# TensorE takes the groups of every second tile in reverse order, and the mean's product through the weights becomes four products

## The chip, the cores and the metric

The kernel runs on one core of a Trainium2 chip. The metric is the device time of one execution in microseconds (us). The figure to beat is the median of three runs of the kernel before, 1464.11 us.

## What is computed

```python
def reference(x, merge_w, merge_b):          # x: 16 x 192 x 128 x 128, float32
    v = group_norm(x, G=32, eps=1e-5)        # mean and variance of 6 channels x 128 x 128, per image
    edges = depthwise_conv3x3(v, [[0,-1,0],[-1,4,-1],[0,-1,0]], padding=1)
    y = conv1x1(v + edges, merge_w)          # 192 -> 192 channels
    return x + y + merge_b
```

Per image, that is a normalisation over groups of six channels, a five-point stencil with 5 in the middle and -1 beside it, a matrix product over 192 channels, a bias, and the input added.

## The kernel before

**Layout.** The 192 channels don't fit in 128 partitions. So an image is cut into an upper and a lower half of 64 rows, and three "streams" lie side by side in each row of the buffer: stream 0 has channels 0 to 127 of the upper half, stream 1 the same channels of the lower half, and stream 2 channels 128 to 191, of the upper half in partitions 0 to 63 and of the lower half in partitions 64 to 127. Channels 0 to 127 are called A here, channels 128 to 191 are called B. All data is float32.

**Tiles.** An image is eight chunks of 8 rows (index g over the whole program, 128 in all). A chunk is two tiles of 4 rows, 512 pixels per stream (index p, 256 in all; h = p % 2 says which of the two, j = p % 16 is the place in the image).

**TensorE, `mix(p)`.** A tile's result is built in three banks of PSUM (`top` for stream 0, `bottom` for stream 1, `both` for stream 2) on top of the input, which ScalarE has copied there. There are four groups of products, and each uses the array in another cut:

- A to A (L497, L498): two products on the whole array, 128 rows by 128 columns;
- B to B (L500, twice): two products on quarters of the array, 64 by 64. On the other two quarters run two products (L442, `sum_top`) that sum a tile of the next image for its statistics;
- B to A (L506, L507): two products side by side on 64 rows by 128 columns;
- A to B (L509, L510): two products side by side on 128 rows by 64 columns.

A float32 product stands in the trace as two instructions. After the tiles j = 1, 4, 8 and 12, `sum_bottom` (L450) adds four products on 128 by 32 columns for the next image's sums. In tile j = 13, between B to B and B to A, stands `group_averages` (L461 to L471), six products one or two columns wide that average the next image's sums over its groups. It waits for VectorE's reduction of these sums (L271). Ahead of tile j = 0 stands `mean_through_weights` (L477 to L481), five products one column wide; their result goes into the bias.

**VectorE.** For each chunk it makes the neighbour sums and the stencil in three long operations (L386, L396, L403), the last of which releases the mix of the chunk. Behind the last chunk of an image it reduces the next image's sums (`reduce_sums`, L269, L271). At the first chunk of an image it works out mean and variance, the inverse deviation and the scaled weights, corrects the borders for the mean, and waits in `total_bias` (L349) for `mean_through_weights`. The buffer of z has two chunks: L396 of chunk g waits until the mix of chunk g-2 is over.

**ScalarE.** Per tile, in program order: `evacuate(p)`, which waits for `mixed_a` and moves streams 0 and 1 with the bias back (L227), then waits for `mixed_b` and moves stream 2 (L230); `seed(p + 2)`, which copies the input of a later tile to the freed banks (L218); the store after each second tile; and a share of the next image's sums of squares (L201 to L207). Behind tile j = 13 it also takes the square root for the deviation (L240).

The engines run their own instruction streams in the order written out, and meet by semaphores alone.

Of the kernel before, what the change touches and what calls it, by code (L numbers as in the profile page):

```python
# [10 lines left out]
ACT = mybir.ActivationFunctionType  # L11
# [3 lines left out]
B, C, H, W = 16, 192, 128, 128  # L15
# [4 lines left out]
P = 128  # L20
CA = 128
CB = C - CA
# [21 lines left out]
SEL = 32  # L44
SEL_TOP = 64
MIX = C + CA + P
CONST_W, CONST_SA, CONST_AA, CONST_BA, CONST_SAB, CONST_AB, CONST_BB = (
    slice(0, MIX), *(slice(MIX + P * n, MIX + P * (n + 1)) for n in range(6)))
CONST_SEL = slice(MIX + 6 * P, MIX + 6 * P + SEL)
CONST_SEL_TOP = slice(MIX + 6 * P, MIX + 6 * P + SEL_TOP)  # L50
CONST_BIAS = slice(MIX + 6 * P + SEL_TOP, MIX + 6 * P + SEL_TOP + 2)
CONSTS = MIX + 6 * P + SEL_TOP + 2

# [12 lines left out]
def top_steps(p):  # L66

    img, j = divmod(p, 2 * SUBS)
    steps = (0, 1) if j == 14 else (2,) if j == 15 else (j + 3,) if j < 13 else ()
    return [(img + (2 if j > 13 else 1), k) for k in steps if img + (2 if j > 13 else 1) < B]  # L70


def conv_preact_kernel(nc: bass.Bass, x, consts, out):
    with ExitStack() as ctx:
# [14 lines left out]
        const = sb("const", [P, CONSTS])  # L89
# [97 lines left out]
        def _(act):  # L187
# [32 lines left out]
            def evacuate(p):  # L220
                g, h = divmod(p, 2)
                img, s = divmod(g, SUBS)
                rows = data(img, SUB * s + PAIR * h, PAIR)
                act.wait_ge(mixed_a, p + 1)
                if p % (2 * SUBS) == 0:
                    act.wait_ge(bias_ready, img + 1)
                act.activation(rows[:, 0:2], ps[:, p % 2, 0:2, :].rearrange("p t (r c) -> p t r c", c=W),  # L227
                               ACT.Identity, bias=bias[:, img % 2, 0:1])
                act.wait_ge(mixed_b, p + 1)
                act.activation(rows[:, 2], ps[:, p % 2, 2, :].rearrange("p (r c) -> p r c", c=W),  # L230
                               ACT.Identity, bias=bias[:, img % 2, 1:2]).then_inc(evacuated, 1)

            def store(g):
                img, s = divmod(g, SUBS)
# [31 lines left out]
        def _(dve):  # L266
# [19 lines left out]
            def scales(img):  # L286
                dve.wait_ge(std_ready, img + 1)
                dve.reciprocal(rstd0, std).then_inc(step, 1)
                dve.wait_ge(step, 4 * img + 1)
                for n in range(2):  # L290
                    r = rstd0[:, n:n + 1]
                    op = dve.scalar_tensor_tensor(out=newton[:, n:n + 1], in0=r, scalar=r, in1=neg_var[:, n:n + 1],
                                                  op0=ALU.mult, op1=ALU.mult)
                op.then_inc(step, 1)
                dve.wait_ge(step, 4 * img + 2)
                dve.tensor_scalar(newton_factor, newton, 0.5, 1.5, ALU.mult, ALU.add).then_inc(step, 1)
                dve.wait_ge(step, 4 * img + 3)
# [5 lines left out]
                dve.tensor_scalar(w[:, C:MIX], const[:, C:MIX], rstd[:, 1:2], None,  # L303
                                  ALU.mult).then_inc(weights_ready, 1)

            def mean_of(*shape):
# [126 lines left out]
        def _(pe):  # L433
# [40 lines left out]
            def mean_through_weights(img):  # L474
                pe.wait_ge(mean_rstd_ready, img + 1)
                m_a, m_b = mean_rstd[:, 0:1], mean_rstd[:, 1:2]
                pe.matmul(bias_sums[:, 0:1], const[:, 0:CA], m_a, start=True, stop=False)  # L477
                pe.matmul(bias_sums[:, 0:1], const[0:CB, C:C + CA], m_b[0:CB, :], start=False, stop=True)  # L478
                pe.matmul(bias_sums[:, 1:2], const[:, C + CA:MIX], m_b, start=True, stop=False)  # L479
                pe.matmul(bias_sums[0:CB, 1:2], const[:, CA:C], m_a, start=False, stop=True)  # L480
                pe.matmul(bias_sums[CB:P, 1:2], const[:, CA:C], m_a, start=False,  # L481
                          stop=True).then_inc(bias_sums_ready, 1)

            def mix(p):
# [12 lines left out]
                pe.matmul(top, w_aa, zt[:, 0], start=False, stop=False, skip_group_check=True)  # L497
                pe.matmul(bottom, w_aa, zt[:, 1], start=False, stop=False, skip_group_check=True)  # L498
                for part, n in ((slice(0, CB), 0), (slice(CB, P), CB)):
                    pe.matmul(both[part, :], w_bb[part, n:n + CB], zt[part, 2], start=False, stop=False,  # L500
                              skip_group_check=True)
                for image_and_step in top_steps(p):
                    sum_top(*image_and_step)
                if j == 13 and img + 1 < B:
                    group_averages(img + 1)
                pe.matmul(top, w_ba[0:CB, :], zt[0:CB, 2], start=False, stop=True, skip_group_check=True)  # L506
                pe.matmul(bottom, w_ba[CB:P, :], zt[CB:P, 2], start=False, stop=True,  # L507
                          skip_group_check=True).then_inc(mixed_a, 1)
                pe.matmul(both[0:CB, :], w_ab, zt[:, 0], start=False, stop=True, skip_group_check=True)  # L509
                pe.matmul(both[CB:P, :], w_ab, zt[:, 1], start=False, stop=True,  # L510
                          skip_group_check=True).then_inc(mixed_b, 1)

            landed(pe, 0)
            pe.wait_ge(consts_loaded, 16)
# [21 lines left out]
def constants(w, b):  # L536
# [10 lines left out]
    w_lhst = np.zeros((P, MIX), np.float32)  # L547
    w_lhst[:, 0:C] = w[0:CA, :]
    for half in range(2):
        part = slice(half * CB, (half + 1) * CB)  # L550
        w_lhst[part, C:C + CA] = w[CA:C, 0:CA]
        w_lhst[part, C + CA + half * CB:C + CA + (half + 1) * CB] = w[CA:C, CA:C]
# [46 lines left out]
```

## Time and profile before

| what | value |
|---|---|
| median of three runs (1464.0, 1464.11, 1466.64) | 1464.11 us |
| profiled execution, its own time | 1466.0 us |
| span of the profiled execution | 1464.2 us |
| TensorE busy | 1436.7 us, 98% |
| VectorE busy | 1386.5 us, 95% |
| ScalarE busy | 1313.3 us, 90% |
| mean granted TensorE clock | 0.994 |

The three busy shares are those of overlapping engines; which of them sets the time is read from the waits and from the rows in order of time. The span is 1.8 us shorter than the profiled execution's own time, which is 1.9 us over the median.

### The profile page before, as it was taken

Reading aid. Unit: us, or ns where it says so; the run is one execution under the profiler, and the core shown is the slowest. Engines: PE = TensorE matmul, PEld = TensorE weight load, DVE = VectorE, ACT = ScalarE, POOL = GpSimd, SP = SyncE. Lnnn points to the kernel's source line nnn. Section 1 sums busy time; section 2 is a strip of 40 time slices with the busy share of each in tenths; the row PEclk is TensorE's granted clock in tenths of the full one; section 3 lists DMA queues with packets and bytes.
Section 4 is the critical chain, followed back from the end, with each engine's and each line's share of the span. In section 5 each row is a group of like instructions: output and inputs, shape, how many; then the busy total and the mean of one; then the engine's idle time right before and its main releaser. Section 6 shows DMA issues by size and latency. Waiting matters only on the chain.

```text
span 1464.2 us, 15696 instructions
## 1 busy us (share of the span) xinstructions
PE 1436.7 (98%) x5996; PEld 416.8 (28%) x5996; DVE 1386.5 (95%) x807; ACT 1313.3 (90%) x1538; POOL 0.2 (0%) x4
## 2 busy tenths in 40 slices
PE   6799999999999999999999999999999999999998
PEld 2223222232222323222232222323223232222322
DVE  2899999999999999999999999999999999999995
ACT  6799999999999899999999999899998999999664
POOL 0000000000000000000000000000000000000000
PEclk9899999999999999999999999999999999999999
DMA  9677787777778777777777778777777777875334
GB/s 399 253 298 293 284 318 278 301 287 309 291 269 322 294 295 296 295 296 289 310 280 303 305 271 317 296 282 298 303 294 286 310 274 292 314 283 231 165 137 175
DMA packets 39386, 417.00 MB, mean 285 GB/s; under 512 B 4368, under 2 KB 4368, under 8 KB 6544
## 3 DMA queue, kind: packets, MB, share of 16 engines
q1 hardware_dynamic: 20880, 211.53, 39.4%
q10 hardware_dynamic: 18432, 204.48, 33.2%
q8 instruction: 47, 0.77, 0.2%
q14 instruction: 27, 0.22, 0.0%
HBM read 211.52 MB, written 204.47 MB: 284 GB/s over the span
## 4 chain that ended last, share of the span: by engine, by line
PE 92%; DVE 4%; DMA 2%; issue 1%; SPq 0%; ACT 0%; DVEq 0%
PE ps L497 18%; PE ps L506 18%; PE ps L500 17%; PE ps L509 17%; PE ps L498 14%; PE xsum L450 4%; DMA edges<-x_dram 2%; DVE z L396 2%; DVE q L386 2%; PE xsum L442 1%; DVE z L403 0%; PE small L461 0%; PE small L477 0%; PE small L479 0%; PE small L478 0%
## 5 line engine op out<-in xcount | busy, mean ns | idle before, releaser
L396 DVE TENSOR_TENSOR z<-q 128x3104 f32<-128x3104 f32 x128 | 434.2, 3392 | 4.0
L403 DVE SCALAR_TENSOR_TENSOR z<-ring,z 128x3104 f32<-128x3104 f32 x128 | 434.1, 3391 | 3.8
L386 DVE TENSOR_TENSOR q<-ring 128x3112 f32<-128x3112 f32 (+1 forms) x128 | 424.7, 3318 | 0.3
L218 ACT COPY ps<-ring 128x1536 f32<-128x1536 f32 x256 | 374.0, 1461 | 22.8 <-ACT ring L230 0.7
L227 ACT ACTIVATE ring<-ps,bias 128x1024 f32<-128x1024 f32 x256 | 284.9, 1113 | 104.1 <-PE ps L507 104.1
L497 PE MATMUL ps<-z,wts 128*128 128x512 f32 x512 | 291.3, 650 | 4.1 <-DVE z L324 3.3
L507 PE MATMUL ps<-z,wts 64*128 64x512 f32 x512 | 289.6, 644 | 0.0
L506 PE MATMUL ps<-z,wts 64*128 64x512 f32 x512 | 289.6, 644 | 0.0
L500 PE MATMUL ps<-z,wts 64*64 64x512 f32 x1024 | 277.7, 618 | 0.0
L509 PE MATMUL ps<-z,wts 128*64 128x512 f32 x512 | 276.7, 621 | 0.0
L510 PE MATMUL ps<-z,wts 128*64 128x512 f32 x512 | 276.1, 620 | 0.0
L442 PE MATMUL xsum<-ring,const 64*64 64x512 f32 x1024 | 273.0, 618 | 0.0
L498 PE MATMUL ps<-z,wts 128*128 128x512 f32 x512 | 263.2, 595 | 0.0
L201 ACT ACTIVATE unused<-ring 128x2048 uint8<-128x2048 f32 x128 | 246.9, 1929 | 11.3 <-DMA ring<-x_dram 11.3
L230 ACT ACTIVATE ring<-ps,bias 128x512 f32<-128x512 f32 x256 | 174.2, 680 | 0.0
L204 ACT ACTIVATE unused<-ring 128x1024 uint8<-128x1024 f32 x128 | 136.0, 1062 | 0.0
L497 PEld LDWEIGHTS ps<-z,wts 128*128 128x128 f32 x512 | 76.4, 188 | 202.6 <-issue 168.8
L498 PEld LDWEIGHTS ps<-z,wts 128*128 128x128 f32 x512 | 96.4, 188 | 126.3 <-issue 126.3
L506 PEld LDWEIGHTS ps<-z,wts 64*128 64x128 f32 x512 | 75.4, 185 | 197.9 <-issue 197.6
L207 ACT ACTIVATE unused<-ring 128x1024 uint8<-128x1024 f32 x120 | 126.4, 1053 | 0.0
L500 PEld LDWEIGHTS ps<-z,wts 64*64 64x64 f32 x1024 | 49.7, 131 | 196.2 <-issue 196.2
L509 PEld LDWEIGHTS ps<-z,wts 128*64 128x64 f32 x512 | 49.0, 135 | 196.2 <-issue 196.2
(64 smaller groups left out, 579.6 us busy)
## 6 DMA issues: line engine op xcount, KB each, us to landing
ring<-x_dram SPq DMA_DIRECT2D x128, 1560.0 KB, 6.5
out_dram<-ring ACTq DMA_DIRECT2D x128, 1560.0 KB, 5.8
edges<-x_dram SPq DMA_DIRECT2D x16, 390.0 KB, 7.2
const<-consts_dram SPq DMA_DIRECT2D x1, 641.0 KB, 10.7
```

The lines of the kernel that those rows point to most:

```text
L218: act.copy(ps[:, p % 2, :, :].rearrange("p t (r c) -> p t r c", c=W), rows).then_inc(seeded, 1)
L227: act.activation(rows[:, 0:2], ps[:, p % 2, 0:2, :].rearrange("p t (r c) -> p t r c", c=W), ACT.Identity, bias=bias[:, img % 2, 0:1])
L386: dve.tensor_tensor(q_rows(s, 1, whole)[:, :, 1:ROW], rows_of(img, r, whole)[:, :, 1:ROW], rows_of(img, r + 1, whole)[:, :, 0:ROW - 1], AL ...
L396: dve.tensor_tensor(z[:, g % 2, :, 1:ROW - 1], q_rows(s, 0, SUB)[:, :, 1:ROW - 1], q_rows(s, 1, SUB)[:, :, 2:ROW], ALU.add).then_inc(s_rea ...
L403: dve.scalar_tensor_tensor(out=zs, in0=rows_of(img, SUB * s, SUB)[:, :, 1:ROW - 1], scalar=5.0, in1=zs, op0=ALU.mult, op1=ALU.subtract).th ...
L442: pe.matmul(xsum[other, :], const[part, CONST_SEL_TOP], xt[part, 0], start=k == 0, stop=False, skip_group_check=True)
L497: pe.matmul(top, w_aa, zt[:, 0], start=False, stop=False, skip_group_check=True)
L498: pe.matmul(bottom, w_aa, zt[:, 1], start=False, stop=False, skip_group_check=True)
L500: pe.matmul(both[part, :], w_bb[part, n:n + CB], zt[part, 2], start=False, stop=False, skip_group_check=True)
L506: pe.matmul(top, w_ba[0:CB, :], zt[0:CB, 2], start=False, stop=True, skip_group_check=True)
L507: pe.matmul(bottom, w_ba[CB:P, :], zt[CB:P, 2], start=False, stop=True, skip_group_check=True).then_inc(mixed_a, 1)
L509: pe.matmul(both[0:CB, :], w_ab, zt[:, 0], start=False, stop=True, skip_group_check=True)
```

## The change

In tiles with h = 0 nothing moves. In tiles with h = 1 the order of the groups is turned round: A to B, B to A, B to B with the sums of the next image, `group_averages` where j = 13, and A to A last. So `mixed_b` is raised ahead of `mixed_a` there, and ScalarE's evacuation takes stream 2 first and streams 0 and 1 last. VectorE's wait for a free buffer of z goes over to `mixed_a`, which is the one raised last now.

`mean_through_weights` has four products instead of five: the constants hold the block of weights from A to B twice side by side (64 columns more), so that one product with 128 columns fills both halves of the partitions. The three products on the whole array come first, the one on 64 rows last.

```diff
+                def evacuate_a():
+                    act.wait_ge(mixed_a, p + 1)
...
+                if h == 0:
+                    evacuate_a()
+                    evacuate_b().then_inc(evacuated, 1)
+                else:
+                    evacuate_b()
+                    evacuate_a().then_inc(evacuated, 1)
...
                 if g > 1:
-                    dve.wait_ge(mixed_b, 2 * (g - 1))
+                    dve.wait_ge(mixed_a, 2 * (g - 1))
...
-                pe.matmul(bias_sums[:, 0:1], const[:, 0:CA], m_a, start=True, stop=False)
-                pe.matmul(bias_sums[:, 0:1], const[0:CB, C:C + CA], m_b[0:CB, :], start=False, stop=True)
-                pe.matmul(bias_sums[:, 1:2], const[:, C + CA:MIX], m_b, start=True, stop=False)
-                pe.matmul(bias_sums[0:CB, 1:2], const[:, CA:C], m_a, start=False, stop=True)
-                pe.matmul(bias_sums[CB:P, 1:2], const[:, CA:C], m_a, start=False,
+                pe.matmul(bias_sums[:, 1:2], const[:, CA:CA + P], m_a, start=True, stop=False)
+                pe.matmul(bias_sums[:, 1:2], const[:, C + CB + CA:CONST_MIX], m_b, start=False, stop=True)
+                pe.matmul(bias_sums[:, 0:1], const[:, 0:CA], m_a, start=True, stop=False)
+                pe.matmul(bias_sums[:, 0:1], const[0:CB, C + CB:C + CB + CA], m_b[0:CB, :], start=False,
                           stop=True).then_inc(bias_sums_ready, 1)
...
+                if h == 0:
+                    whole_of_a()
+                    b_to_b()
+                    for image_and_step in top_steps(p):
+                        sum_top(*image_and_step)
+                    b_to_a().then_inc(mixed_a, 1)
+                    a_to_b().then_inc(mixed_b, 1)
+                else:
+                    a_to_b()
+                    b_to_a()
+                    b_to_b().then_inc(mixed_b, 1)
+                    for image_and_step in top_steps(p):
+                        sum_top(*image_and_step)
+                    if j == 13 and img + 1 < B:
+                        group_averages(img + 1)
+                    whole_of_a().then_inc(mixed_a, 1)
```

`whole_of_a`, `b_to_b`, `b_to_a` and `a_to_b` hold the products of L497/L498, L500, L506/L507 and L509/L510 as they were; `evacuate_a` and `evacuate_b` those of L227 and L230.

On TensorE, behind the last product of `group_averages` in tile j = 13 and on into tile j = 14 of the first image, there stood before:

```order
L471 MATMUL small<-sums,const 128x1
L506 MATMUL ps<-z,wts 128x512
L507 MATMUL ps<-z,wts 128x512
L509 MATMUL ps<-z,wts 64x512
L510 MATMUL ps<-z,wts 64x512
L497 MATMUL ps<-z,wts 128x512
L498 MATMUL ps<-z,wts 128x512
L500 MATMUL ps<-z,wts 64x512 x2
L442 MATMUL xsum<-ring,const 64x512 x4
L506 MATMUL ps<-z,wts 128x512
L507 MATMUL ps<-z,wts 128x512
L509 MATMUL ps<-z,wts 64x512
```

At the same place there stands now (L485 is the last product of `group_averages`, L512/L513 A to A, L517 B to B, L456 the sums, L522/L523 B to A, L527/L528 A to B):

```order
L485 MATMUL small<-sums,const 128x1
L512 MATMUL ps<-z,wts 128x512
L513 MATMUL ps<-z,wts 128x512
L512 MATMUL ps<-z,wts 128x512
L513 MATMUL ps<-z,wts 128x512
L517 MATMUL ps<-z,wts 64x512 x2
L456 MATMUL xsum<-ring,const 64x512 x4
L522 MATMUL ps<-z,wts 128x512
L523 MATMUL ps<-z,wts 128x512
L527 MATMUL ps<-z,wts 64x512
L528 MATMUL ps<-z,wts 64x512
L527 MATMUL ps<-z,wts 64x512
```

Two products are left of tile 13 behind the averages instead of four, since the other two stand ahead of them now; A to A of tile 13 meets A to A of tile 14, and A to B of tile 14 meets A to B of tile 15.

On TensorE around `mean_through_weights` of the second image, there stood before:

```order
L509 MATMUL ps<-z,wts 64x512
L510 MATMUL ps<-z,wts 64x512
L477 MATMUL small<-pairs,const 128x1
L478 MATMUL small<-pairs,const 128x1
L479 MATMUL small<-pairs,const 128x1
L480 MATMUL small<-pairs,const 64x1
L481 MATMUL small<-pairs,const 64x1
L497 MATMUL ps<-z,wts 128x512
```

and now (L491 to L494 are the four products):

```order
L512 MATMUL ps<-z,wts 128x512
L513 MATMUL ps<-z,wts 128x512
L491 MATMUL small<-pairs,const 128x1
L492 MATMUL small<-pairs,const 128x1
L493 MATMUL small<-pairs,const 128x1
L494 MATMUL small<-pairs,const 128x1
L512 MATMUL ps<-z,wts 128x512
```

The small products stand between products on the whole array on both sides, and one of them is gone.

## Rows read from the trace of the kernel before

**Rows 1.** Page, head: span, busy time by engine, granted clock in 40 slices.

```profile
span 1464.2 us, 15696 instructions
PE 1436.7 (98%) x5996; PEld 416.8 (28%) x5996; DVE 1386.5 (95%) x807; ACT 1313.3 (90%) x1538; POOL 0.2 (0%) x4
...
PEclk9899999999999999999999999999999999999999
```

**Rows 2.** Waits: engine, line, waited for: total us, times, longest us.

```profile
DVE bias L349 <- PE small L481: 17.5, 15, 1.7
...
PEld small L461 <- DVE sums L271: 15.7, 15, 4.2
```

**Rows 3.** First product of the averages (L461): shortest/median/longest ns, first and last start us.

```profile
L461 PE MATMUL small<-sums,const x32: 250/272/371, 41.7 to 1361.3; 128*128 128x2 f32 x32
```

**Rows 4.** VectorE in order of time, one image: start us, us, line [idle before].

```profile
1096.22 0.68 DVE L271 TENSOR_REDUCE sums<-xsum 128x1 f32<-128x512 f32 x1
...
1112.73 0.16 DVE L349 TENSOR_TENSOR bias<-const,small 128x2 f32<-128x2 f32 x1 [1.19 <-PE small L481]
```

**Rows 5.** TensorE in order of time, same image: start us, us, line, array rows*columns.

```profile
1097.01 0.38 PE L461 MATMUL small<-sums,const 128*128 128x2 f32 x2
...
1098.15 0.36 PE L471 MATMUL small<-sums,const 128*128 128x1 f32 x2
1098.44 0.70 PE L506 MATMUL ps<-z,wts 64*128 64x512 f32 x1
...
1099.51 0.65 PE L509 MATMUL ps<-z,wts 128*64 128x512 f32 x1
...
1100.53 1.13 PE L497 MATMUL ps<-z,wts 128*128 128x512 f32 x2
...
1102.45 0.65 PE L500 MATMUL ps<-z,wts 64*64 64x512 f32 x2
...
1104.35 0.70 PE L506 MATMUL ps<-z,wts 64*128 64x512 f32 x1
...
1106.43 1.14 PE L497 MATMUL ps<-z,wts 128*128 128x512 f32 x2
...
1111.47 0.38 PE L477 MATMUL small<-pairs,const 128*128 128x1 f32 x2
1111.78 0.38 PE L478 MATMUL small<-pairs,const 64*128 64x1 f32 x2
...
1112.49 0.20 PE L481 MATMUL small<-pairs,const 128*64 128x1 f32 x1
```

**Rows 6.** Weight loads (PEld) beside the products (PE), same image.

```profile
1101.07 0.19 PEld L498 LDWEIGHTS ps<-z,wts 128*128 128x128 f32 x1 [0.25 <-issue]
...
1101.50 1.02 PE L498 MATMUL ps<-z,wts 128*128 128x512 f32 x2
1101.50 0.19 PEld L498 LDWEIGHTS ps<-z,wts 128*128 128x128 f32 x1 [0.25 <-issue]
```

**Rows 7.** Stretches of the first image: length, busy by engine, granted clock, DMA.

```profile
40.50:47.30 6.80, 5.63 (x20) 3.61 (x22) 3.85 (x9) 1.97 (x3) 0.00 (x0) 0.50 1.00 426
47.30:50.70 3.40, 2.26 (x14) 1.09 (x12) 3.26 (x10) 3.40 (x4) 0.00 (x0) 1.00 1.02 429
50.70:57.60 6.90, 3.65 (x8) 1.40 (x8) 6.78 (x10) 5.65 (x10) 0.00 (x0) 0.51 0.56 231
```

**Rows 8.** TensorE in order of time around these stretches.

```profile
37.32 1.07 PE L450 MATMUL xsum<-ring,const 128*32 128x512 f32 x8
41.67 0.58 PE L461 MATMUL small<-sums,const 128*128 128x2 f32 x2 [3.27 <-DVE sums L271]
...
49.70 0.38 PE L477 MATMUL small<-pairs,const 128*128 128x1 f32 x2 [1.14 <-DVE pairs L300]
```

**Rows 9.** Page, costliest groups: the two evacuations (total us, mean ns, idle before).

```profile
L227 ACT ACTIVATE ring<-ps,bias 128x1024 f32<-128x1024 f32 x256 | 284.9, 1113 | 104.1 <-PE ps L507 104.1
...
L230 ACT ACTIVATE ring<-ps,bias 128x512 f32<-128x512 f32 x256 | 174.2, 680 | 0.0
```

More of the change, by code:

```diff
@@ L46 @@
 MIX = C + CA + P
[L47 to L52, printed above, removed]
+CONST_MIX = MIX + CB
+CONST_SA, CONST_AA, CONST_BA, CONST_SAB, CONST_AB, CONST_BB = (
+    slice(CONST_MIX + P * n, CONST_MIX + P * (n + 1)) for n in range(6))
+SELECTIONS = CONST_MIX + 6 * P
+CONST_SEL = slice(SELECTIONS, SELECTIONS + SEL)
+CONST_SEL_TOP = slice(SELECTIONS, SELECTIONS + SEL_TOP)
+CONST_BIAS = slice(SELECTIONS + SEL_TOP, SELECTIONS + SEL_TOP + 2)
+CONSTS = SELECTIONS + SEL_TOP + 2
 STEPS = 2 * SUBS
@@ L223, in evacuate, with evacuate_b @@
                 rows = data(img, SUB * s + PAIR * h, PAIR)
-                act.wait_ge(mixed_a, p + 1)
                 if p % (2 * SUBS) == 0:
                     act.wait_ge(bias_ready, img + 1)
[L227 to L231, printed above, removed]
+                def evacuate_a():
+                    act.wait_ge(mixed_a, p + 1)
+                    return act.activation(rows[:, 0:2], ps[:, p % 2, 0:2, :].rearrange("p t (r c) -> p t r c", c=W),
+                                          ACT.Identity, bias=bias[:, img % 2, 0:1])
+                def evacuate_b():
+                    act.wait_ge(mixed_b, p + 1)
+                    return act.activation(rows[:, 2], ps[:, p % 2, 2, :].rearrange("p (r c) -> p r c", c=W),
+                                          ACT.Identity, bias=bias[:, img % 2, 1:2])
+                if h == 0:
[4 more added lines that the diff above has]
+                    evacuate_a().then_inc(evacuated, 1)
             def store(g):
@@ L302, in scales @@
                 dve.tensor_scalar(w[:, 0:C], const[:, 0:C], rstd[:, 0:1], None, ALU.mult)
-                dve.tensor_scalar(w[:, C:MIX], const[:, C:MIX], rstd[:, 1:2], None,
+                dve.tensor_scalar(w[:, C:MIX], const[:, C + CB:CONST_MIX], rstd[:, 1:2], None,
                                   ALU.mult).then_inc(weights_ready, 1)
@@ L496, in mix @@
                 pe.wait_ge(seeded, p + 1)
[L497 to L511, printed above, removed]
+                def whole_of_a():
+                    pe.matmul(top, w_aa, zt[:, 0], start=False, stop=h == 1, skip_group_check=True)
+                    return pe.matmul(bottom, w_aa, zt[:, 1], start=False, stop=h == 1, skip_group_check=True)
@@ new lines, in b_to_b, with b_to_a @@
+                def b_to_b():
+                    for part, n in ((slice(0, CB), 0), (slice(CB, P), CB)):
+                        op = pe.matmul(both[part, :], w_bb[part, n:n + CB], zt[part, 2], start=False, stop=h == 1,
+                                       skip_group_check=True)
+                    return op
+                def b_to_a():
+                    pe.matmul(top, w_ba[0:CB, :], zt[0:CB, 2], start=False, stop=h == 0, skip_group_check=True)
+                    return pe.matmul(bottom, w_ba[CB:P, :], zt[CB:P, 2], start=False, stop=h == 0,
+                                     skip_group_check=True)
@@ new lines, in a_to_b @@
+                def a_to_b():
+                    pe.matmul(both[0:CB, :], w_ab, zt[:, 0], start=False, stop=h == 0, skip_group_check=True)
+                    return pe.matmul(both[CB:P, :], w_ab, zt[:, 1], start=False, stop=h == 0, skip_group_check=True)
+                if h == 0:
[14 more added lines that the diff above has]
+                    whole_of_a().then_inc(mixed_a, 1)
@@ L546, in constants @@
     sel = np.where(ga[:, None] == np.arange(SEL_TOP)[None, :], np.float32(1.0), np.float32(0.0))
-    w_lhst = np.zeros((P, MIX), np.float32)
+    w_lhst = np.zeros((P, CONST_MIX), np.float32)
     w_lhst[:, 0:C] = w[0:CA, :]
+    w_lhst[:, C:C + CB] = w[0:CA, CA:C]
+    from_b = C + CB
     for half in range(2):
         part = slice(half * CB, (half + 1) * CB)
-        w_lhst[part, C:C + CA] = w[CA:C, 0:CA]
-        w_lhst[part, C + CA + half * CB:C + CA + (half + 1) * CB] = w[CA:C, CA:C]
+        w_lhst[part, from_b:from_b + CA] = w[CA:C, 0:CA]
+        w_lhst[part, from_b + CA + half * CB:from_b + CA + (half + 1) * CB] = w[CA:C, CA:C]
     bias_cols = np.stack([b[0:CA], np.concatenate([b[CA:C], b[CA:C]])], axis=1)
```

## Prediction

> **What bounds the kernel now.** I read the head of the page first: TensorE is busy 98% of the span, VectorE 95%, and the clock is full but for the ends [rows 1]. Two engines so close to the span mean that either may be the limit, so the waits decide. TensorE does not idle in a middle image: what waits for VectorE at L461 is its weight load [rows 2], while the product itself follows its predecessor at once. VectorE has one wait worth naming, L349 in `total_bias` for the last product of `mean_through_weights`: 17.5 us over 15 images, 1.2 us in a usual one [rows 2, 4]. All its other work is back to back. So TensorE sets the pace, one image every (1361.3 - 41.7) / 15 = 88.0 us [rows 3], and VectorE is only 1.2 us per image behind it. Whatever TensorE saves, no more than 17.5 us can come of it.
>
> There is also a loop through both engines. VectorE ends the sums at 1096.22 + 0.68 = 1096.90, TensorE starts the averages at 1097.01, 0.11 later, and its last mean product ends at 1112.49 + 0.20 = 1112.69, when VectorE goes on at L349 [rows 4, 5]. From there VectorE has 88.0 - 15.7 - 0.1 = 72.2 us of own work to the next sums. The stretch of TensorE from L461 to the end of L481, 15.7 us, is thus on the path whichever engine has slack elsewhere.
>
> **What a change of array cut costs.** In a run of equal cuts the two weight loads of L498 stand 0.43 us apart (1101.07 and 1101.50), each at the start of the product ahead of its own; 0.43 is the step from one instruction to the next, 0.86 that of a product [rows 6]. The pair that opens a cut of 128 columns lasts 1.13 instead of 1.02 (L497), since its second weights were not loaded ahead: 0.11 us [rows 5, 6]. From the last L498 (1101.50 + 0.43 = 1101.93) to L500 at 1102.45 it is 0.52, or 0.09 over the step [rows 5, 6]. A change into 128 columns costs 0.09 + 0.11 = 0.20. A to B takes 1100.53 - 1099.51 = 1.02 with 0.86 of streaming, so a change into 64 columns costs about 0.15 [rows 5].
>
> **What the change does on TensorE.** Two tiles had eight such changes of cut, four of each kind: 1.4 us. Now A to B meets A to B and A to A meets A to A: six remain, 1.05 us, 0.34 less. That is 8 x 0.34 = 2.7 us per image. `sum_bottom` stands on the seam after j = 1, 4, 8 and 12 and takes 0.2 + 3 x 0.15 = 0.6 of it back; the averages now lead into A to A without a change of cut (0.2 gained). It leaves 2.2 to 2.3 us per image. If TensorE were alone that would be 16 x 2.2 = 35 us, but the cap above holds.
>
> **The stretch on the path.** Before, A to A took 1.92 (1100.53 to 1102.45), B to B with two sums 1.90, B to A 1.07, A to B 1.02, and tile 15 as a whole 5.04 (1106.43 to 1111.47), of which B to B with one sum is the remaining 1.03 [rows 5]. A seam with no change of cut takes 0.11 from the group behind it (0.05 with 64 columns) and 0.09 from the one ahead. So now, from L461 on: the averages 1.36 (1.43 before, whose last step went into another cut); A to A of tile 13, 1.73; A to A of tile 14 with weights ahead, 1.82; B to B and sums 1.90; B to A 1.06; A to B 0.92; A to B of tile 15, 0.95; B to A 1.06; B to B 1.03; A to A 1.83; four small products. Before, these small products stood 0.31 apart because each had another cut, and took 1112.69 - 1111.47 = 1.22 in all; now two steps are like those of the averages (0.22), one is 0.31, and the last product lasts 0.38: 1.15 [rows 5]. The sum is 14.8 against 15.7, 0.9 us less. TensorE also stands ready ahead of L461 now, so the 0.11 us between the sums and it may shrink a little. VectorE's wait at L349 falls from 1.2 to between 0.2 and 0.3, I take 0.2, in 13 images and to nothing in the first and last of the 15: 17.5 - 2.6 = 14.9 us gained.
>
> **Small terms.** The last evacuation is that of streams 0 and 1 (1113 ns) instead of stream 2 (680 ns) [rows 9]: 0.43 more, less 0.14 of seam and some 0.05 of queueing, so +0.2. The constants are 32 KB longer, at 426 GB/s [rows 7] 0.1 us. On ScalarE the later evacuation of an odd tile is hidden by the 104 us in which it waited for TensorE [rows 9]; without that cover it would be 0.43 us for each of 128 tiles, 55 us. Sum of all this: -14.6 us.
>
> **The clock, which I take to decide.** Up to now TensorE had no pause at L461. Now it saves 2.25 us per image, the period shrinks by about 1.0, and the other 1.25 us it stands ahead of L461, for it can't average before VectorE has reduced. Right behind come 1.4 us of products one or two columns wide. Together that is 2.6 us without a 512-column product in every image, against 1.4 before. The first image shows what such pauses do. At 40.5 the granted clock fell from 2.4 to 1.2 GHz; TensorE had stood since 37.32 + 1.07 = 38.4, that is 2.1 us [rows 7, 8]. At 50.7 it fell again, after 1.14 us of idleness and 1.0 us of small mean products, 2.1 us together [rows 7, 8]. The averages alone (1.4 us) never brought it down in 15 images [rows 1]. A pause of 2.6 us is on the side of the two that did. Price: the level held at least 3.4 us each time (47.3 to 50.7; the low stretches were 6.8 long but for the most part without dense work in the first half) [rows 7]. I take 3.4 us at half speed, 1.7 us lost, since dense work follows the pause at once; 6.8 us or 3.4 lost is the upper bound, nothing the lower. It would lie just behind L461, on the path, so VectorE's wait at L349 becomes 0.2 + 1.7 = 1.9. I take 14 of the 15 images: 14 x 1.7 = 23.8, less 0.6 that the last image's slack covers: +23.2.
>
> The Trainium skill states in "TensorE: Matmul & The Clock Gate", Part 1, that "the default state is throttled, and activity releases the throttle", so a pause that the trace doesn't have now may cost clock when it appears. By the rows alone it is 23.2 us; with the gate left out the sum is the 14.6 us gain.
>
> **Sum.** 1466.0 - 14.6 + 23.2 = 1474.6 us for an execution like the profiled one; that one was 1.9 us over the median of the runs shown, so 1472.6, and I say 1472.5.
>
> **Rivals.**
>
> *The clock holds (24%).* For it: only two falls are on record, both near the start while chunks were still arriving. Against: both came after pauses shorter than the new one. Time 1464.1 - 14.6 = 1449.5, with VectorE's whole wait gone 1464.1 - 17.5 + 0.3 = 1446.9 at best. It decides from the count: 14.6 / 1.7 = 8 or 9 images with a fall bring the time back to that of before; fewer make the kernel faster.
>
> *About half of the images fall (8%).* Then gain and loss cancel: 1461 to 1467, no change.
>
> *Weights are not loaded ahead across the seams (5%).* The loads of A to A of tile 14 and A to B of tile 15 would start with their first product, so the stretch keeps 0.11 + 0.11 + 0.05: 15.1. The wait at L349 is then 0.5, the gain 17.5 - 13 x 0.5 - 0.3 = 10.7; TensorE saves only some 1.3 us per image, the pause is 0.6 + 1.4 = 2.0, and the clock may hold: 1453.4. Against it: L498's weights load at 1101.07 and 1101.50, each 0.43 us ahead of the product that uses them and beside one on the same rows [rows 6].
>
> The Trainium skill, in the same page's Part 3, "What overlaps and what doesn't", says that a weight load overlaps a running product only when it is for other rows of the array. By that rule this rival would be the case. The trace disagrees for L498, whose load and predecessor both use all 128 rows.
>
> *The low clock lasts longer (7%).* With 6.8 us at half speed in each of ten or more images: 1464.1 - 14.6 + 10 x 3.4 = 1483 and above.
>
> **How the numbers follow.** The forecast has 56%; its own range is 1466 to 1479 (10 falls to 15, some of them longer). Runs of this kernel spread by 0.18%, so 0.2% or 2.9 us is about what tells a change from none. Slower: 0.56 + 0.07, less 0.02 for its lower edge, 0.61. Same: 0.08. Faster: 0.24 + 0.05 + 0.02 = 0.31. To hold 8 in 10 the range must reach from the case of a full clock to the forecast's upper edge: 1448 to 1479.
>
> **What the next profile would show.** Right: L349 waits about 1.9 us in most images; TensorE stands some 1.2 us ahead of the averages; the granted clock is at half for some 3.4 us behind them, mean clock near 0.97; pairs of A to A instructions after A to A last 1.02 and not 1.13. Wrong: a clock of 0.99 and a wait at L349 of 0.2 (then 1449.5); no pause ahead of the averages, which would say that TensorE lost its gain elsewhere, at z or at ScalarE's seeds; VectorE's long operations longer than 3.4 us.

## The result, and the profile after

The changed kernel took 1476.03 us (median of 4 executions, 1473.04 to 1476.43) against 1465.11 us of the kernel before; the ratio of the means is 1.0069, with a 95% interval of 1.0052 to 1.0087. It is slower, by between 0.5 and 0.9%. The prediction said 1472.5 us, 0.57% over the median then known.

First the head of the page after: span, busy times, granted clock.

```profile
span 1471.3 us, 15632 instructions
...
PE 1425.9 (97%) x5964; PEld 436.1 (30%) x5964; DVE 1387.7 (94%) x807; ACT 1316.6 (89%) x1538; POOL 0.2 (0%) x4
...
PEclk9899999999999999999999999999999999999999
```

TensorE is busy 10.8 us less than before and the span is 7.1 us longer [rows 1]. The row of the clock looks as it did: a slice is 37 us long and can't show a few microseconds. The mean over the execution does: 0.979 for the profiled execution (1473.04 us), 0.977 for the other three (1475.65 to 1476.43), 0.994 before.

The waits of the kernel after (engine, line, waited for: total us, times, longest). L363 is what L349 was, L475 what L461 was.

```profile
PE small L475 <- DVE sums L285: 19.7, 16, 3.1
DVE bias L363 <- PE small L494: 17.1, 15, 1.6
...
DVE z L410 <- PE ps L513: 6.1, 13, 0.7
```

The first row is new: TensorE itself now stands ahead of the averages. Before, only its weight load did [rows 2], save for the averages at the start of the kernel. Those at the start make up 3.1 us of the row; the other 15 stand in a tile j = 13 each, and below they are counted in order of time, the first to the fifteenth. VectorE's wait for the mean products is as long in total as it was, and a wait at L410 has been added.

The same stretch of TensorE twice, in order of time (start us, us, line, array). First the pause ahead of the first averages of the 15, and from the second averages on:

```profile
127.49 0.27 PE L475 MATMUL small<-sums,const 128*128 128x2 f32 x1 [0.31 <-DVE sums L285]
...
214.64 0.38 PE L475 MATMUL small<-sums,const 128*128 128x2 f32 x2 [1.21 <-DVE sums L285]
...
216.00 1.11 PE L512 MATMUL ps<-z,wts 128*128 128x512 f32 x2
216.95 1.02 PE L513 MATMUL ps<-z,wts 128*128 128x512 f32 x2
217.38 0.19 PEld L512 LDWEIGHTS ps<-z,wts 128*128 128x128 f32 x1 [0.24 <-issue]
217.82 1.03 PE L512 MATMUL ps<-z,wts 128*128 128x512 f32 x2
...
222.60 0.65 PE L527 MATMUL ps<-z,wts 128*64 128x512 f32 x1
223.09 0.59 PE L527 MATMUL ps<-z,wts 128*64 128x512 f32 x1
223.52 0.59 PE L527 MATMUL ps<-z,wts 128*64 128x512 f32 x1
223.95 0.59 PE L527 MATMUL ps<-z,wts 128*64 128x512 f32 x1
...
228.42 0.28 PE L491 MATMUL small<-pairs,const 128*128 128x1 f32 x2
...
229.07 0.38 PE L494 MATMUL small<-pairs,const 64*128 64x1 f32 x2
```

and from the thirteenth on:

```profile
1189.60 0.38 PE L475 MATMUL small<-sums,const 128*128 128x2 f32 x2 [1.14 <-DVE sums L285]
...
1190.95 1.88 PE L512 MATMUL ps<-z,wts 128*128 128x512 f32 x2
1192.63 1.92 PE L513 MATMUL ps<-z,wts 128*128 128x512 f32 x2
1194.34 1.14 PE L512 MATMUL ps<-z,wts 128*128 128x512 f32 x2
...
1205.70 0.38 PE L494 MATMUL small<-pairs,const 64*128 64x1 f32 x2
```

The pause in brackets, 1.21 and 1.14 us, is there both times. In the first, the stretch takes 229.07 + 0.38 - 214.64 = 14.81 us, where it took 15.7 [rows 5]. The pair L512 in tile 14 lasts 1.03; its first weights were loaded ahead, at 217.38, during L513 of tile 13; and the A to B instructions of tiles 14 and 15 follow each other at 0.43 across the seam (223.09 to 223.52). In the second, the pairs behind the averages last 1.9 us instead of 1.1 and 1.0, and the stretch 16.48. The stretches of time with the granted clock (the column behind POOL's: 1.00 is 2.4 GHz, 0.50 is 1.2) say why:

```profile
1186.20:1189.60 3.40, 2.26 (x11) 0.50 (x9) 3.40 (x4) 3.31 (x3) 0.00 (x0) 1.00 0.23 95
1189.60:1191.10 1.50, 1.50 (x13) 1.50 (x14) 1.50 (x2) 1.18 (x3) 0.00 (x0) 1.00 0.96 233
1191.15:1194.55 3.40, 3.40 (x5) 1.34 (x5) 2.82 (x6) 0.00 (x0) 0.00 (x0) 0.50 0.85 360
1194.60:1206.10 11.50, 11.50 (x53) 4.06 (x52) 9.97 (x17) 11.24 (x14) 0.00 (x0) 1.00 0.71 269
```

TensorE stood 1.1 us, then ran its 1.4 us of narrow products, and the clock was at 1.2 GHz for the 3.4 us behind. Such a stretch is called a low stretch from here on. In this execution one follows the third averages and all later ones, 13 of 15. The first and second have none. TensorE stood only 0.31 us ahead of the first, but 1.21 us ahead of the second, as long as ahead of any later one. VectorE in the same image:

```profile
1194.65 3.39 DVE L410 TENSOR_TENSOR z<-q 128x3104 f32<-128x3104 f32 x1 [0.61 <-PE ps L513]
...
1206.12 0.16 DVE L363 TENSOR_TENSOR bias<-const,small 128x2 f32<-128x2 f32 x1 [1.25 <-PE small L494]
```

It waits twice, 1.86 us together, where it waited 1.19 before [rows 4].

### The profile page after: what moved, and what is told of

It is laid out like the page before. It is cut to its first block, busy times and chain, and to the rows that moved or that the text cites. A ratio compares the mean times of both kernels' runs of the same rounds, so it can differ in the third digit from the quotient of the medians.

```text
span 1471.3 us, 15632 instructions
## 1 busy us (share of the span) xinstructions
PE 1425.9 (97%) x5964; PEld 436.1 (30%) x5964; DVE 1387.7 (94%) x807; ACT 1316.6 (89%) x1538; POOL 0.2 (0%) x4
## 4 chain that ended last, share of the span: by engine, by line
DVE 47%; PE 29%; issue 21%; DMA 2%; SPq 0%; DVEq 0%; ACT 0%
DVE z L410 22%; DVE q L400 21%; PE ps L512 6%; PE ps L513 6%; PE ps L522 5%; PE ps L517 5%; PE ps L527 4%; DMA edges<-x_dram 2%; DVE z L417 1%; PE xsum L456 1%; DVE q L398 1%; DVE sums L285 1%; PE small L475 0%; PE small L494 0%; SPq L164 0%
## 5 line engine op out<-in xcount | busy, mean ns | idle before, releaser
L410 DVE TENSOR_TENSOR z<-q 128x3104 f32<-128x3104 f32 x128 | 434.2, 3392 | 10.0 <-PE ps L513 6.1
L512 PE MATMUL ps<-z,wts 128*128 128x512 f32 x512 | 294.2, 656 | 5.3 <-DVE z L338 3.4
L522 PE MATMUL ps<-z,wts 64*128 64x512 f32 x512 | 289.6, 644 | 0.0
L523 PE MATMUL ps<-z,wts 64*128 64x512 f32 x512 | 289.6, 644 | 0.0
L517 PE MATMUL ps<-z,wts 64*64 64x512 f32 x1024 | 277.7, 618 | 0.0
L513 PE MATMUL ps<-z,wts 128*128 128x512 f32 x512 | 274.9, 619 | 0.0
L456 PE MATMUL xsum<-ring,const 64*64 64x512 f32 x1024 | 273.2, 618 | 0.0
L527 PE MATMUL ps<-z,wts 128*64 128x512 f32 x512 | 258.9, 612 | 0.0
L528 PE MATMUL ps<-z,wts 128*64 128x512 f32 x512 | 258.5, 611 | 0.0
L513 PEld LDWEIGHTS ps<-z,wts 128*128 128x128 f32 x512 | 100.3, 196 | 133.4 <-issue 133.4
L522 PEld LDWEIGHTS ps<-z,wts 64*128 64x128 f32 x512 | 75.4, 184 | 209.8 <-issue 209.8
L512 PEld LDWEIGHTS ps<-z,wts 128*128 128x128 f32 x512 | 86.2, 196 | 170.4 <-issue 129.9
L527 PEld LDWEIGHTS ps<-z,wts 128*64 128x64 f32 x512 | 55.3, 134 | 184.9 <-issue 184.9
L517 PEld LDWEIGHTS ps<-z,wts 64*64 64x64 f32 x1024 | 49.8, 131 | 196.7 <-issue 196.7
## 6 DMA issues: line engine op xcount, KB each, us to landing
const<-consts_dram SPq DMA_DIRECT2D x1, 673.0 KB, 10.8
```

The lines of the kernel that those rows point to most:

```text
L456: pe.matmul(xsum[other, :], const[part, CONST_SEL_TOP], xt[part, 0], start=k == 0, stop=False, skip_group_check=True)
L512: pe.matmul(top, w_aa, zt[:, 0], start=False, stop=h == 1, skip_group_check=True)
L513: return pe.matmul(bottom, w_aa, zt[:, 1], start=False, stop=h == 1, skip_group_check=True)
L517: op = pe.matmul(both[part, :], w_bb[part, n:n + CB], zt[part, 2], start=False, stop=h == 1, skip_group_check=True)
L523: return pe.matmul(bottom, w_ba[CB:P, :], zt[CB:P, 2], start=False, stop=h == 0, skip_group_check=True)
L527: pe.matmul(both[0:CB, :], w_ab, zt[:, 0], start=False, stop=h == 0, skip_group_check=True)
```

## The experiments

### The pause filled

One more product in tile j = 13, whose result nobody reads, wide in one kernel and narrow in the other.

```diff
                     if j == 13 and img + 1 < B:
+                        for _ in range(1):
+                            pe.matmul(small[:, 8:512], const[:, 0:CA], const[:, 0:504], start=True, stop=True,
+                                      skip_group_check=True)  # fill_narrow: small[:, 8:10], const[:, 0:2]
                         group_averages(img + 1)
```

> The changed kernel with one more product in every tile j = 13, ahead of the wait for the sums: 504 columns on the whole array into a part of a bank that nobody reads. It takes about 0.85 us, less than the 1.14 to 1.21 us in which TensorE stands ahead of the averages. Theory (the low clock behind the pause is what makes the change slow): with the pause filled the granted clock holds, L363 waits about 0.2 us, the time is 1451 us, 1.0% below the kernel before. Rival (the loss is the new order itself, a seam or an eviction that comes late, and the clock is a bystander): 1473 to 1477 us as the changed kernel, or longer by what the product adds.

> The control to the filled pause: the same added product at the same place, 2 columns wide instead of 504. Theory (clock): a product of 2 columns does not count as work, the clock falls as in the changed kernel, 1473 to 1477 us, mean clock 0.977 to 0.979. Rival (any instruction in the pause, or the shift of the order, keeps the clock or cures the wait): about 1451 us.

Measured: 1451.83 us with the wide product (ratio to the kernel before 0.9904, interval 0.9891 to 0.9918) and 1475.75 us with the narrow one (1.0068, 1.0053 to 1.0083). Mean clock of the profiled executions 0.994 against 0.978; the first has no low stretch behind the averages, the second has one behind each of the 15. The waits of VectorE with the wide product:

```profile
DVE bias L363 <- PE small L494: 3.4, 14, 0.4
```

and with the narrow one:

```profile
DVE bias L363 <- PE small L494: 17.4, 15, 1.4
```

The two kernels have the same instructions in the same order and differ in the columns of one product per image. The one that does more is 24 us faster. So the loss is not in the order, the seams or the evictions; it is the clock behind the pause. And the sum without it was right: 1451 us was expected.

The narrow kernel shows one thing more. TensorE around its first averages, and the clock behind them:

```profile
126.00 0.38 PE L545 MATMUL small<-const 128*128 128x2 f32 x2
126.53 0.38 PE L475 MATMUL small<-sums,const 128*128 128x2 f32 x2
...
127.89 1.62 PE L512 MATMUL ps<-z,wts 128*128 128x512 f32 x2
...
128.40:131.70 3.30, 3.30 (x5) 1.35 (x4) 2.88 (x7) 0.51 (x2) 0.00 (x0) 0.50 0.80 323
```

Here TensorE stood 0.15 us (126.38 to 126.53), and from the start of the added product to the next wide one it is 1.9 us. A low stretch followed all the same, while in the changed kernel none followed the second averages, with 2.6 us (1.21 and 1.36) between wide products. So the length of this gap does not decide by itself.

### The parts apart

The order with the old five mean products on the new constants (the diff below), and, the other way round, the kernel before with the four mean products and the constants of the change and nothing else of it:

```diff
# order_only, against the changed kernel
-                pe.matmul(bias_sums[:, 1:2], const[:, CA:CA + P], m_a, start=True, stop=False)
-                pe.matmul(bias_sums[:, 1:2], const[:, C + CB + CA:CONST_MIX], m_b, start=False, stop=True)
                 pe.matmul(bias_sums[:, 0:1], const[:, 0:CA], m_a, start=True, stop=False)
-                pe.matmul(bias_sums[:, 0:1], const[0:CB, C + CB:C + CB + CA], m_b[0:CB, :], start=False,
+                pe.matmul(bias_sums[:, 0:1], const[0:CB, C + CB:C + CB + CA], m_b[0:CB, :], start=False, stop=True)
+                pe.matmul(bias_sums[:, 1:2], const[:, C + CB + CA:CONST_MIX], m_b, start=True, stop=False)
+                pe.matmul(bias_sums[0:CB, 1:2], const[:, CA:C], m_a, start=False, stop=True)
+                pe.matmul(bias_sums[CB:P, 1:2], const[:, CA:C], m_a, start=False,
                           stop=True).then_inc(bias_sums_ready, 1)
```

> The changed kernel with the mean's five products as before (constants of the changed one). Theory: the pause and the clock's fall come from the order alone; five products end 0.1 to 0.2 us later than four, 15 times on the path, 1476 + 2 = 1478 us. Rival (the fall needs both parts): 1452 to 1456 us.

> The kernel before with the mean's product in four products and the wider constants, the order of all tiles as before. Theory: the last product ends 0.09 us sooner per image, on the engine that sets the pace and on the path; no pause appears; 15 x 0.09 = 1.4 us, so 1463 to 1465 us, same within 0.2%. Rival (the four products are what brings the pause or the clock's fall): 1470 us or more.

Measured: the order alone 1477.81 us (ratio 1.0085, 1.0068 to 1.0102) at a clock of 0.977; the mean alone 1464.76 us against 1465.84 (0.9991, 0.9982 to 1.0000) at 0.995. Both as expected: the order carries the loss, and the four products are worth about 1 us, at the edge of what these runs can tell. The profile of the order alone has a low stretch behind each of the 15 averages, and one of them, the sixth, is twice as long as the rest:

```profile
571.45:578.20 6.75, 6.75 (x12) 3.20 (x12) 5.54 (x7) 2.35 (x3) 0.00 (x0) 0.50 0.58 239
```

So the length that the prediction kept as its upper bound occurs, once in the 15.

### Needed work in the pause instead of added work

The averages of tile j = 13 behind its A to A products, or between the two:

```diff
# averages_last
-                    if j == 13 and img + 1 < B:
-                        group_averages(img + 1)
                     whole_of_a().then_inc(mixed_a, 1)
+                    if j == 13 and img + 1 < B:
+                        group_averages(img + 1)
```

> The changed kernel with the averages of tile j = 13 behind its A to A products instead of ahead of them. Theory: 1.8 us of needed products fill the pause of 1.15 us, the averages start some 0.7 us behind the sums, and 1.73 us of products have left the stretch between averages and mean products. It ends at 0.7 + 13.1 = 13.8 us behind the sums, before VectorE gets to L363 (14.6 us), so no wait is left there: VectorE is the bound, period 86.9 us, clock 0.99, 1465.1 - 17.5 + 0.3 = 1448 us. Rival (the order alone is what costs): 1473 us or more. Third possibility: TensorE's slack of about 1 us per image now lies at its waits for z and brings the clock down there, 1455 to 1475.

> The changed kernel with the averages of tile j = 13 between its two A to A products. One product (1.0 us with the change of cut) fills the pause to about 0.2 us; the stretch from averages to mean products loses 0.86 us and ends at 14.0 us behind the sums, still before VectorE comes to L363. Theory: VectorE is the bound as with both products ahead, clock 0.99, 1445 to 1448 us; TensorE's slack lies elsewhere. Rival (one product's time is not enough against the clock's fall): 1455 us or more.

Measured: 1445.6 us with both ahead (ratio 0.9862, 0.9849 to 0.9876) and 1445.48 us with one ahead (0.9861, 0.9846 to 0.9876). These are the fastest kernels of this study, 1.4% under the kernel before and 2.1% under the changed one. With both ahead TensorE, in order of time, has no gap at the averages:

```profile
1166.31 1.13 PE L512 MATMUL ps<-z,wts 128*128 128x512 f32 x2
1167.29 1.02 PE L513 MATMUL ps<-z,wts 128*128 128x512 f32 x2
1168.15 0.28 PE L475 MATMUL small<-sums,const 128*128 128x2 f32 x2
```

and VectorE reaches L363 without a wait, right behind its own work:

```profile
1181.95 0.17 DVE L344 TENSOR_TENSOR q<-q,mean 128x3 f32<-128x3 f32 x1
1182.03 0.15 DVE L363 TENSOR_TENSOR bias<-const,small 128x2 f32<-128x2 f32 x1
```

TensorE's slack has gone to its waits for z. It is harmless there: between 70 and 1430 us the clock stays at 2.4 GHz, which refutes the third possibility of the expectation.

```profile
PE ps L512 <- DVE z L417: 9.9, 33, 1.5
```

VectorE is the bound: behind the start of the kernel it waits for nobody. I expected 1448 and 1445 to 1448 us.

### The same move in the kernel before

```diff
# before_averages_last: mix of the kernel before
-                if j == 13 and img + 1 < B:
-                    group_averages(img + 1)
...
                 pe.matmul(both[CB:P, :], w_ab, zt[:, 1], start=False, stop=True,
                           skip_group_check=True).then_inc(mixed_b, 1)
+                if j == 13 and img + 1 < B:
+                    group_averages(img + 1)
```

> The kernel before, order of the groups untouched, with the averages of tile j = 13 behind its last products instead of between B to B and B to A. VectorE's wait at L349 goes (the averages start 2 us later and 2.1 us of products have left the stretch; it ends about 15.7 us behind the sums or a little sooner). Theory: TensorE without a pause sets the pace here, so the move gains only a change of cut and a half, 0.2 us in each of 15 images: 1462 to 1465 us. Then the gain of 20 us with the averages moved needs the reversed order's shorter TensorE work as well. Rival: the move alone does it, 1446 to 1450 us.

Measured: 1463.93 us against 1466.34 (ratio 0.9989, 0.9980 to 0.9998). The time is as expected. That VectorE's wait at L349 would go was wrong:

```profile
DVE bias L349 <- PE small L481: 14.6, 15, 1.1
```

With TensorE as the bound, VectorE waits for it somewhere whatever the order. The reversed groups lose 12 us alone, the moved averages gain 2, and together, with the four mean products, they gain 20.

### A pause without the change

One VectorE reduction more ahead of the sums of the kernel before, and the same with the added wide product:

```diff
                 if s == SUBS - 1 and img + 1 < B:
+                    dve.tensor_reduce(spare[:, :], const[:, 0:DELAY], AX.X, ALU.add)   # DELAY = 1120
                     reduce_sums(img + 1)
```

> The kernel before, order untouched, with one more VectorE reduction (1120 elements, about 1.2 us, its result is not used) ahead of the reduction of the next image's sums. It makes the averages wait 1.1 us as in the changed kernel, with none of the change's edits. If only the pause itself counts: 15 x 1.1 = 17 us, 1482 us at a clock of 0.99. Theory (the clock falls behind such a pause, 1.7 us lost each time, in 13 to 15 images): 1504 to 1508 us at a mean clock near 0.975. Rival (the fall of the clock belongs to the new order): 1482 us.

> The late sums on the kernel before, and in the pause the added product of 504 columns. Theory: the clock holds, what is left is the 1.1 us by which the sums come later, 1482 to 1484 us at a clock of 0.99, 22 us less than without the product, although it is one product more. Rival: no less than without it.

Measured: 1490.69 us (four executions, 1485.34 to 1494.45, mean clocks 0.986 to 0.992) without the product, 1482.81 us (1480.91 to 1483.34, 0.994) with it. The direction is the theory's: the pause alone brings the clock down in the old order, and the wide product cures it, by 8 us. But the size was wrong: 1504 to 1508 us was expected, and 22 us for the cure. The profiled execution, the fastest of the four, has three low stretches, not 13. TensorE ahead of one of them, and 91 us later where none followed:

```profile
394.46 0.38 PE L464 MATMUL small<-sums,const 128*128 128x2 f32 x2 [1.10 <-DVE sums L273]
...
485.33 0.38 PE L464 MATMUL small<-sums,const 128*128 128x2 f32 x2 [1.10 <-DVE sums L273]
```

and the clock behind each:

```profile
397.35:400.70 3.35, 3.35 (x7) 1.11 (x4) 3.28 (x7) 2.80 (x3) 0.00 (x0) 0.50 0.28 118
...
488.80:492.20 3.40, 3.40 (x18) 1.15 (x16) 3.33 (x7) 3.31 (x5) 0.00 (x0) 1.00 0.95 330
```

So a pause of one length brings the clock down in one image and not in another. In the changed kernel the low stretches follow each other at 88.75 us, here at 358.4 us both times, which is four images (three of 89.2 and one of 90.8). An image with a low stretch took 88.8 us in the changed kernel, one without takes 89.2 here.

### The pause at another beat

If the moment of the pause decides as well, the changed kernel had so many low stretches because its image, at 88.8 us with one, brought the next pause round after nearly the 88.75 us at which they recur. A kernel whose image takes 88.75 us without one should have few of them: a low stretch makes one image 1.7 us longer, and from then on the pauses come at another moment of that beat and stay there. For that the changed kernel got 1.6 us more work per image on each engine, TensorE's in tile 6 at first and then in tile 1:

```diff
                     total_bias(img)
+                    for _ in range(2):
+                        dve.tensor_reduce(spare[:, _:_ + 1], const[:, 0:EXTRA], AX.X, ALU.add)   # EXTRA = 760
...
+                    if j == 1:                            # longer_image: j == 6, in the branch h == 0
+                        pe.wait_ge(bias_ready, img + 1)   # longer_image_tile1 alone
+                        for _ in range(2):
+                            pe.matmul(small[:, 8:512], const[:, 0:CA], const[:, 0:504], start=True, stop=True,
+                                      skip_group_check=True)
```

> The changed kernel with 1.7 us more work per image on both engines: two VectorE reductions of 760 elements behind L363, and on TensorE two products of 504 columns ahead of tile j = 6, neither used. The pause ahead of the averages stays as it was, about 1.2 us. With no fall of the clock the image takes 87.1 + 1.7 = 88.8 us, which is the spacing at which the falls came in the changed kernel; with a fall it takes 90.5. If a pause of this length were enough by itself: 13 to 15 falls, 1451.8 + 27 + 15 x 1.7 = 1500 to 1505 us. If the place of the pause in time counts too, and the changed kernel was in step with it: after at most one or two falls the pause stays out of step, 1479 to 1482 us at a mean clock near 0.99.

Measured: 1483.8 us (1482.05 to 1484.29) and a clock of 0.994 to 0.995 in all four executions. That is neither of the two times expected, and this run does not tell the theories apart, since its pause was not where it should be. TensorE stood at tile 2 instead, where VectorE's longer work had delayed z, and went through the averages without a stop:

```profile
246.16 1.13 PE L516 MATMUL ps<-z,wts 128*128 128x512 f32 x2 [1.18 <-DVE z L419]
...
70.00:1470.00 1400.00, 1378.17 (x5820) 422.31 (x5814) 1373.19 (x799) 1270.88 (x1478) 0.00 (x0) 1.00 0.72 280
```

It still shows something. The pause of 1.18 us or more came in 14 images, with wide products on both sides of it, and the clock stayed at 2.4 GHz from 70 to 1470 us. Standing still for this long did not bring it down there; in the changed kernel 1.4 us of narrow products followed.

With the products in tile 0 instead, nothing would have kept TensorE from writing a bank of PSUM while VectorE reads the mean's product from it. That is a race, so this variant has no time:

> As the longer image, but TensorE's two added products stand ahead of tile j = 0 instead of j = 6. At j = 6 they came behind the wait for z in tile 2, so TensorE's slack was spent there (1.18 us) and no pause was left ahead of the averages; now the added work of the two engines comes at the same time and the pause ahead of the averages should be back, 1.0 to 1.1 us. Without a fall an image takes 87.14 + 1.61 = 88.75 us. If a pause of this length were enough by itself: 13 to 15 falls of the clock, 1451.8 + 16 x 1.61 + 15 x 1.7 = 1500 to 1503 us. If its place in time decides as well: few falls or none, 1477 to 1483 us at a mean clock of 0.99, as the image with the falls, not the one without, was in step in the changed kernel.

In tile 1, behind a wait for the bias, that is ruled out:

> As the longer image, but TensorE's two added products stand in tile j = 1 (ahead of its A to A) instead of tile j = 6. At j = 6 they came behind the wait for z in tile 2, so TensorE's slack was spent there (1.18 us) and no pause was left ahead of the averages; now the added work of the two engines comes in the same part of the image and the pause ahead of the averages should be back, 1.0 to 1.1 us. Without a fall an image takes 87.14 + 1.61 = 88.75 us. If a pause of this length were enough by itself: 13 to 15 falls of the clock, 1451.8 + 16 x 1.61 + 15 x 1.7 = 1500 to 1503 us. If its place in time decides as well: few falls or none, 1477 to 1483 us at a mean clock of 0.99, as the image with the falls, not the one without, was in step in the changed kernel.

Measured: 1484.32 us (six executions, 1479.04 to 1491.26, mean clocks 0.986 to 0.994), 1.3 us over the range expected where the place in time decides too and 16 us under the other. The profiled one took 1479.37 us, inside that range, and has one low stretch, behind the second averages. TensorE there and in a late image:

```profile
218.12 0.38 PE L479 MATMUL small<-sums,const 128*128 128x2 f32 x2 [1.19 <-DVE sums L287]
...
1195.42 0.38 PE L479 MATMUL small<-sums,const 128*128 128x2 f32 x2 [1.14 <-DVE sums L287]
```

and the clock behind the first, and for the rest of the kernel:

```profile
219.60:222.90 3.30, 3.30 (x5) 1.30 (x5) 2.89 (x6) 0.00 (x0) 0.00 (x0) 0.50 0.83 349
...
230.00:1460.00 1230.00, 1213.01 (x5128) 372.67 (x5124) 1215.05 (x709) 1114.49 (x1299) 0.00 (x0) 1.00 0.74 280
```

TensorE stands 1.12 to 1.20 us ahead of the averages from the second on, as in the changed kernel, and there the same pause cost 13 low stretches. It does 1.6 us more work per image and its clock is better. "A pause of this length is enough by itself" is refuted. That the moment of the pause is what counts besides fits these kernels, but it is not shown by itself: no run moved the moment alone. And four of the other five executions, at 0.986 to 0.991, had more than one low stretch by their clock and time (1491.26 - 1479.04 = 12.2 us, some seven at 1.7 us). They have no trace, so their number is worked out, not seen, and why they differ from the profiled one is open.

## Why the prediction was right

**The bound and the cap.** Right. TensorE's work fell by more than 17.5 us (from the second averages to the third an image took 87.1 us, 1.1 of them the pause, where it took 88.1 us without a pause before: 2.1 us less in each of 15 images), and with the averages moved the time fell by about that and not by 35 us: 1465.84 to 1445.6 is 20.2 us. It is some 3 us more than the cap, because the cap counted the idle time at L349 alone. Without the wait L363 starts 0.09 us ahead of the end of L344 (1182.03 against 1181.95 + 0.17), and the next operation follows it after 0.06 us, where it followed L349 after 0.18 (1112.73 to 1112.91 in the trace of before). That is 0.2 us more per image, 3 us in 15.

**The price of a change of cut.** The total is right, and partly by luck. The stretch from the averages to the mean's last product was put at 14.8 us and took 14.81, but two of its terms missed in opposite directions. A to A of tile 13 took 1.82 (216.00 to 217.82) where 1.73 was put: behind the narrow products its first pair lasts 1.11, nearly as at a change of cut. The four mean products took 1.03 (228.42 to 229.45) where 1.15 was put. The other nine terms are within 0.01. The rival by which weights are not loaded ahead across a seam is out: the load of L512 stands at 217.38, during the product ahead of it, and the pair L512 of tile 14 lasts 1.03, not 1.13. The Trainium skill states in "TensorE: Matmul & The Clock Gate", Part 3, "What overlaps and what doesn't", that a weight load overlaps a running product only when it is for other rows of the array; this trace disagrees here too, as both use all 128 rows.

**The pause.** Right in place, 1.13 to 1.21 us for 1.25 predicted, from the second averages on; ahead of the first it was 0.31.

**The clock.** Right in kind and price. A low stretch costs 1.7 us: the averages-to-mean stretch is 16.48 with it and 14.81 without. The profiled execution has 13, where I took 14. That the count came so near was luck, see the next step. Put into the sum, 1466.0 - 14.6 + 13 x 1.7 - 0.6 is 1472.9, and it took 1473.04. The other three took 1475.65 to 1476.43 us at a clock of 0.977, like the narrow-product kernel, whose profile has 15 low stretches; with 15 the sum is 1474.6 + 1.7 = 1476.3. The median is 3.5 us over the forecast for these 1.7 us, and for the 1.9 us that I took off towards the median of the runs before; the later runs of that kernel (1465.11 to 1466.34 by group) show that most of this correction had no ground.

**The reason for the count.** This step failed. It said that 2.6 us without wide products is longer than the two gaps that had brought the clock down, hence a fall in nearly every image. But a gap of 2.5 us gave three low stretches in the late-sums kernel, one in the last experiment, and 2.6 us gave none at the second averages here; and a gap of 1.9 us gave one in the narrow kernel. The account that fits all these counts is that an image with a low stretch took 88.8 us, nearly the 88.75 us at which the low stretches follow each other, so that each pause met the same moment as the one before. It is argued from the counts and not shown. The forecast was right in number by a step that was incomplete.

**VectorE's waits.** The step that put all of 1.9 us at L363 missed. The sum is right (0.61 + 1.25 = 1.86), but in the image shown a third of it is at L410, 6.1 of 23.2 us over all images; its buffer of z is released late when tile 13 runs at the low clock. It changes nothing in the time, since both lie ahead of the same meeting point.

## What to carry to other kernels

When a faster engine would have to wait for a slower one, look at what the wait does before counting the gain: here 1.2 us of standing still, followed by narrow products, cost 1.7 us in 13 to 15 of 15 images, and turned a gain of 14 us into a loss of 11. Give the engine needed work to do in that place, and take work out of the stretch that the other engine waits for: moving six small products behind one large one did both. And when two engines are within 1% of each other, price a saving on one by the other's idle time, not by its own length.

## What the runs showed of the hardware

- At 2.4 GHz a float32 product of 512 columns whose cut of the array is that of the product ahead costs 0.43 us per instruction; a change of cut costs 0.09 us of waiting and 0.11 (128 columns) or 0.05 us (64 columns) for the second weights. Behind products one or two columns wide the 0.11 is there without a change of cut (the pair at 216.00 lasts 1.11).
- A pause of 1.1 to 1.2 us with 1.4 us of products one or two columns wide behind it was followed by 3.4 us at 1.2 GHz in 13 of 15 images. With a product of 2 columns added in the pause it was 15 of 15, with one of 504 columns none. A pause as long with wide products on both sides brought none in 14 images.
- A gap as long gave low stretches in 1 and 3 of 15 images in two other kernels. In those profiles that show several, they follow each other at 88.75 us or at 358.4 us. What the chip compares, and when, these runs leave open.
